# Expert token lists built one at a time inside the experts' stage, and causal masks over the two diagonal tiles

### What does this kernel compute?

```python
causal = jnp.tril(jnp.ones((T, T), dtype=bool))          # T = 256
att = jnp.where(causal, att, -jnp.inf)
att = jax.nn.softmax(att, axis=-1)
...
scores = jax.nn.sigmoid(x @ gate_weight.T)               # 8192 tokens x 16 experts
capacity = math.ceil(n / E * TOP_K)                      # 1024
topk_score, topk_ids = jax.lax.top_k(scores.T, capacity)
xg = x[topk_ids]
gate = jax.nn.silu(jnp.einsum('ecd,efd->ecf', xg, Wg))
up = jnp.einsum('ecd,efd->ecf', xg, Wu)
out = jnp.einsum('ecf,edf->ecd', gate * up, Wd)
out = out * topk_score[..., None]
y = jnp.zeros((n, d), x.dtype).at[topk_ids.reshape(-1)].add(out.reshape(-1, d))
```

### What does the change do?

Two parts. The mask of the causal layer is written over the first and the third tile of 128 columns alone (the two on the diagonal), and the middle tile gets scores only; the token layers keep their masks. The choice of tokens and the experts become one block: the bisection and the prefix sums stay ahead, and then the lists are made one expert at a time. The first two lists and the tables of a third stand ahead of the first expert; the others are made inside the experts' loop, the tables on VectorE in four steps, one behind each part of an expert's weighing, and the 64 matmuls on TensorE between an expert's gate/up products and the next one's transposes. The multiply that GpSimd made for one of two experts is now VectorE's. The list's PSUM region is the free part of the banks of the down product.

```diff
+        def pe_mask(ph, dst, mask):
+            part = lambda x: x[:, 0:SCOLS]
+            if ph is not tok:
+                part = lambda x: x[:, 0:SCOLS].rearrange("p (x c) -> p x c", c=P)[:, 0:3:2, :]
+            nc.tensor.matmul(part(dst), eyeb[:], part(mask), start=True, stop=ph is not tok)
...
-            nc.tensor.matmul(dst[:, 0:SCOLS], eyeb[:], maskb[:, masks, :], start=True, stop=False)
+            pe_mask(ph, dst, maskb[:, masks, :])
...
-        choose(nc, a, sd, ids_d, N, CAP)
-        experts(nc, a, xs, ids_d, out, N, CAP)
+        route(nc, a, xs, sd, ids_d, out, N, CAP)
...
+        ps_cnt, ps_tr = ps_x[0], ps_g
+        ps_id = [x[:, 2 * D:2 * D + 64] for x in ps_y]
...
             for u in U:
-                load(u, u)
+                weights(u, u)
+            for u in U:
+                keep_ids(0, u)
+                load_ids(0, u)
             with sp.Fori(0, E // 2 - 1) as i:
                 for u in U:
-
+                    keep_ids(i + 1, u)
                     sp.wait_ge(y_st, (i * 2 + u + 1) * (16 * G))
-                    load(i * 2 + u + 2, u)
+                    load_ids(i + 1, u)
+                    weights(i * 2 + u + 2, u)
...
+            def table_step(j, u, k):
+                grid = [P, NBLK, SEG, 32]
+                lane = iotab[:].unsqueeze(1).unsqueeze(1).to_broadcast(grid)
+                part = lambda w: hlT[:, w, :, bass.ds((j * 2 + u) * SEG, SEG)].unsqueeze(3).to_broadcast(grid)
+                if k == 0:
+                    dve.wait_ge(idp_ok[u], j + 1)
+                    lo = oh_lo[u][:].rearrange("p (c s) w l -> p c s w l", s=SEG)
+                    nc.vector.tensor_tensor(lo[:, :, :, 0, :], lane, part(1), ALU.is_equal).then_inc(oc[u], 1)
+                if k == 1:
+                    hi = oh_hi[u][:].rearrange("p (c s) l -> p c s l", s=SEG)
+                    nc.vector.tensor_tensor(hi, lane, part(0), ALU.is_equal).then_inc(hi_ok[u], 1)
+                if k == 2:
+                    dve.wait_ge(oc[u], j * 2 + 1)
+                    nc.vector.tensor_tensor(oh_lo[u][:, :, 1, :], oh_lo[u][:, :, 0, :],
+                                            tileb[:].unsqueeze(2).to_broadcast([P, NTILE, 32]), ALU.mult).then_inc(oc[u], 1)
+                if k == 3:
+                    dve.wait_ge(oc[u], j * 2 + 2)
+                    nc.vector.tensor_scalar(oh_lo[u][:, :, 0, :], oh_lo[u][:, :, 0, :], partc[:], None,
+                                            ALU.mult).then_inc(oh_ok[u], 1)
...
-            def weigh(e, u):
+            def weigh(e, u, table=None):
                 for k in range(NX):
                     dve.wait_ge(y_ps, e * NX + k + 1)
...
                     last.then_inc(y_ok, 1)
-            read_xT(0)
-            with dve.Fori(0, E // 2 - 1) as i:
+                    if table is not None:
+                        table_step(table, 1 - u, k)
+
+            def pair(i, tables):
                 for u in U:
                     hidden(i * 2 + u)
+                    read_ids(i + 1, u)
                     read_xT(i * 2 + (u + 1))
-                    weigh(i * 2 + u, u)
+                    weigh(i * 2 + u, u, i + (1 + u) if u < tables else None)
+            for k in range(4):
+                table_step(0, 0, k)
+            for k in range(4):
+                table_step(0, 1, k)
+                if k == 1:
+                    read_ids(0, 0)
+            for k in range(4):
+                table_step(1, 0, k)
+                if k == 1:
+                    read_ids(0, 1)
+            read_xT(0)
+            with dve.Fori(0, E // 2 - 2) as i:
+                pair(i, 2)
+            pair(E // 2 - 2, 1)
...
+            def ids(j, u):
+                pe.wait_ge(y_ok, (j * 2 + (u - 2)) * NX + 1 if not isinstance(j, int) or j else 1)
+                pe.wait_ge(oh_ok[u], j + 1)
+                pe.wait_ge(hi_ok[u], j + 1)
+                pe.wait_ge(idi_ok[u], j + 1)
+                for t in range(NTILE):
+                    last = nc.tensor.matmul(ps_id[u][0:32, 0:64], oh_hi[u][:, t, :],
+                                            oh_lo[u][:, t].rearrange("p w l -> p (w l)"),
+                                            start=(t == 0), stop=(t == NTILE - 1))
+                last.then_inc(idp_ok[u], 1)
+
-            def down(i, u):
+            def down(i, u, listed=True):
                 e = i * 2 + u
+                if listed:
+                    pe.wait_ge(idi_ok[u], i + 3)
...
+            ids(0, 0)
+            ids(0, 1)
             transposes(0, 0)
             with pe.Fori(0, E // 2 - 1) as i:
                 gate_up(i, 0)
+                ids(i + 1, 0)
                 transposes(i, 1)
                 down(i, 0)
                 gate_up(i, 1)
+                ids(i + 1, 1)
                 transposes(i + 1, 0)
                 down(i, 1)
```

More of the change, by code:

```diff
@@ L503, in pe_scores1 @@
             dst = bank[s][h % 4]
-            nc.tensor.matmul(dst[:, 0:SCOLS], eyeb[:], maskb[:, masks, :], start=True, stop=False)
+            pe_mask(ph, dst, maskb[:, masks, :])
             for t, (c0, f0, w) in enumerate(qcols):
                 last = nc.tensor.matmul(dst[:, c0:c0 + w], qT[s][:, h, t * P:(t + 1) * P],
-                                        kT[s][:, h, f0:f0 + w], start=False, stop=(t == T - 1))
+                                        kT[s][:, h, f0:f0 + w], start=False,
+                                        stop=(t == T - 1), skip_group_check=ph is not tok)
             ph.inc(last, "sc1", s)
@@ L521, in pe_scores2 @@
             dst = bank[s][h % 2]
-            nc.tensor.matmul(dst[:, 0:SCOLS], eyeb[:], mseq[s][:] if ph is tok else maskb[:, 3, :], start=True, stop=False)
+            pe_mask(ph, dst, mseq[s] if ph is tok else maskb[:, 3, :])
             for t, (c0, f0, w) in enumerate(kcols):
                 last = nc.tensor.matmul(dst[:, c0:c0 + w], kT[s][:, h, t * P:(t + 1) * P],
-                                        qT[s][:, h, f0:f0 + w], start=False, stop=(t == T - 1))
+                                        qT[s][:, h, f0:f0 + w], start=False,
+                                        stop=(t == T - 1), skip_group_check=ph is not tok)
             ph.inc(last, "sc2", s)
@@ L1517, in _, with route @@
                 causal_layer(pe, tensor_causal, car)
-def choose(nc, a, sd, ids_d, N, CAP):
+def route(nc, a, xs, sd, ids_d, out, N, CAP):
     SEG = P // E
@@ L1530, in choose @@
     NTILE = SEG * NBLK
-    HI = CAP // 32
+    G = CAP // P
+    HALF = 512
+    NHALF = CAP // HALF
+    y_out = out.rearrange("b s d -> (b s) d")
+    U = (0, 1)
     with ExitStack() as ctx:
-        sb = lambda name, shape, dt: ctx.enter_context(nc.sbuf_tensor("sel_" + name, shape, dt))
         sem = Semaphores(nc)
[L1535 to L1565, removed]
@@ new lines, in route @@
+        sel = lambda name, shape, dt: ctx.enter_context(nc.sbuf_tensor("sel_" + name, shape, dt))
+        sc = sel("sc", [P, LEN], F32)
+        same = sel("same", [P, P], F32)
+        before = sel("before", [P, P], F32)
+        bits = sel("bits", [P, 30], I32)
+        iota = sel("iota", [P, 32], F32)
+        iotab = sel("iotab", [P, 32], BF16)
+        partc = sel("partc", [P, 1], F32)
+        tilec = sel("tilec", [P, NTILE], F32)
+        tileb = sel("tileb", [P, NTILE], BF16)
+        thr = sel("thr", [P, 1], F32)
@@ new lines, in route @@
+        cand = sel("cand", [P, 1], F32)
+        cnt = sel("cnt", [P, 1], F32)
+        flag = sel("flag", [P, 1], F32)
+        junk = sel("junk", [P, LEN], F32)
+        gt = sel("gt", [P, LEN], F32)
+        eq = sel("eq", [P, LEN], F32)
+        scan = sel("scan", [P, LEN], F32)
+        ones = sel("ones", [P, LEN], F32)
+        cnts = sel("cnts", [P, 4], F32)
+        slot = sel("slot", [P, LEN], I32)
+        part_i = sel("part_i", [P, LEN], I32)
+        hilo = sel("hilo", [P, 2, LEN], F32)
@@ new lines, in route @@
+        hlT = sel("hlT", [P, 2, NBLK, P], BF16)
+        oh_hi = [sel(f"oh_hi{u}", [P, NTILE, 32], BF16) for u in range(2)]
+        oh_lo = [sel(f"oh_lo{u}", [P, NTILE, 2, 32], BF16) for u in range(2)]
+        ids_f = [sel(f"ids_f{u}", [32, 32], F32) for u in range(2)]
+        ids_i = [sel(f"ids_i{u}", [32, 32], I32) for u in range(2)]
+        sb = lambda name, shape, dt: ctx.enter_context(nc.sbuf_tensor("exp_" + name, shape, dt))
+        eye = sb("eye_x", [P, P], F32)
+        wg = [sb(f"wg{u}", [P, 2, FF], F32) for u in U]
@@ new lines, in route @@
+        wu = [sb(f"wu{u}", [P, 2, FF], F32) for u in U]
+        wd = [sb(f"wd{u}", [P, FC, D], F32) for u in U]
+        idx = [sb(f"idx{u}", [P, G], I32) for u in U]
+        xg = [sb(f"xg{u}", [P, G, XROW], F32) for u in U]
+        xT = sb("xT", [P, 2, CAP], F32)
+        hid = sb("hid", [P, NHALF, FC, HALF], F32)
+        sg = [sb(f"sg{u}", [P, HALF], F32) for u in U]
+        yb = [sb(f"yb{u}", [P, G, D], F32) for u in U]
+        ps_x = [ctx.enter_context(nc.psum_tensor(f"ps_x{i}", [P, 512], F32)) for i in range(2)]
```

(334 more changed lines are left out.)

1 line of the change is left out of this document (removed).

### What did one profiled run look like?

How to read it: one execution, slowest core, us unless ns; L and a number is a source line. 1 busy time by engine, 2 the same in 40 slices (tenths; PEclk the granted TensorE clock), 3 DMA queues, 4 the chain that set the end, 5 groups by cost and what they waited for, 6 DMA issues and landing times. The chain is left out here.

```text
span 5667.3 us, 119255 instructions
## 1 busy us (share of the span) xinstructions
PE 5117.5 (90%) x41810; PEld 4014.3 (71%) x41810; DVE 3504.7 (62%) x8939; ACT 2573.6 (45%) x5128; POOL 1120.5 (20%) x1056
## 2 busy tenths in 40 slices
PE   0799999999999999999999999699999822899999
PEld 0578777777778777778777777477777612677777
DVE  6566666666666666666666666577777577222222
ACT  0355555555555555555555555355555500111111
POOL 6111111111111111111111111000000002333343
PEclk9999999999999999999999999899999956999999
DMA  6544444444444444444444444244444200333332
GB/s 104 102 96 93 86 98 94 103 94 95 86 96 96 103 92 95 87 94 97 103 94 95 87 96 95 68 90 92 95 96 92 70 6 6 98 65 82 85 86 40
DMA packets 1283993, 488.96 MB, mean 86 GB/s; under 512 B 1086531, under 2 KB 1270560, under 8 KB 1283872
## 3 DMA queue, kind: packets, MB, share of 16 engines
q1 hardware_dynamic: 1256224, 450.68, 36.5%
q0 software_dynamic: 27648, 36.72, 4.1%
HBM read 162.87 MB, written 60.28 MB: 39 GB/s over the span
## 5 line engine op out<-in xcount | busy, mean ns | idle before, releaser
L754 ACT ACTIVATE pT<-banks 128x384 f32<-128x384 f32 x1920 | 924.9, 491 | 785.4 <-PE banks L524 785.0
L972 DVE TENSOR_REDUCE mx<-banks 128x4 f32<-128x768 f32 x768 | 719.0, 949 | 293.6 <-PE banks L506 293.5
L1155 POOL TENSOR_TENSOR rstd<-ve,half 128x2 f32<-128x2 f32 x288 | 218.8, 760 | 3069.5 <-DVE ve L881 3069.5
L504 PE MATMUL banks<-maskb,eyeb 128*128 128x384 bf16 x1920 | 633.8, 330 | 52.2 <-DMA qkT<-stack 25.3
L506 PE MATMUL banks<-qkT 128*128 128x192 bf16 (+2 forms) x3840 | 634.6, 247 | 0.0
L524 PE MATMUL banks<-qkT 128*128 128x192 bf16 (+2 forms) x3840 | 632.3, 247 | 0.0
L622 PE MATMUL banks<-w,pT 128*128 128x192 f32 x3072 | 554.5, 330 | 0.0
L622 PEld LDWEIGHTS banks<-w,pT 128*128 128x128 f32 x3072 | 492.7, 190 | 42.4 <-issue 21.9
L522 PE MATMUL banks<-mseq,eyeb 128*128 128x384 bf16 x1536 | 501.4, 326 | 10.0 <-DMA qkT<-mrT 5.7
L608 PE MATMUL banks<-nT,w 128*128 128x256 f32 x1920 | 473.3, 383 | 7.2 <-DMA b<-in_b 3.1
L1915 PE MATMUL ps_g<-exp_xT,exp_wg 64*128 64x512 f32 x1152 | 476.0, 594 | 1.0 <-ACT exp_xT L1829 1.0
(11 more groups left out here) (202 smaller groups left out, 8909.9 us busy)
## 6 DMA issues: line engine op xcount, KB each, us to landing
hcur<-hbuf SPq DMA_DIRECT2D x164, 192.0 KB, 2.6
resid<-hbuf SPq DMA_DIRECT2D x160, 192.0 KB, 2.5
amb<-am_d SPq DMA_DIRECT2D x130, 192.0 KB, 3.0
hbuf<-hout SPq DMA_DIRECT2D x128, 192.0 KB, 2.0
exp_wg<-in_ewg SPq DMA_DIRECT2D x16, 768.0 KB
exp_wu<-in_ewu SPq DMA_DIRECT2D x16, 768.0 KB
exp_wd<-in_ewd SPq DMA_DIRECT2D x16, 576.0 KB
xs<-xr SPq DMA_DIRECT2D x32, 272.0 KB, 2.2
```

Source lines behind the costliest of these rows:

```text
L504: nc.tensor.matmul(dst[:, 0:SCOLS], eyeb[:], maskb[:, masks, :], start=True, stop=False)
L754: ph.inc(nc.scalar.activation(pT[s][:, h % NPT, :], bank[s][h % 2][:, 0:SCOLS], ACT.Exp, scale=SCALE), "p", s)
L972: last = nc.vector.tensor_reduce(mx[s][:, :, at].rearrange("p t h -> p h t"), src[:, :, 0:SCOLS].rearrange("p h (t k) -> p h t k", t=T), A ...
```

### How fast was the old version?

| | before |
|---|---|
| median of 3 runs | 5709.36 us (5707.49 to 5717.35) |
| profiled execution | 5669.09 us, span 5667.3 us |
| TensorE busy over the span | 5117.5 us (90%), mean granted clock 0.969 |
| VectorE, ScalarE, GpSimd busy | 3504.7, 2573.6, 1120.5 us |
| 4000 to 4500 us (causal layer): TensorE, VectorE, ScalarE busy | 475.71, 369.56, 289.07 us; granted clock 1.00 |
| exponential of one head (L754), mean | 491 ns |
| 4525 to 4645 us (bisection, prefix sums): TensorE, VectorE busy | 23.41, 74.36 us; granted clock 0.52 |
| 4648 to 4832 us (lists): TensorE, VectorE, GpSimd busy | 49.14, 130.60, 56.54 us; granted clock 0.61 |
| 4832 to 5667 us (experts): TensorE, VectorE, GpSimd busy | 816.07, 199.99, 311.36 us; granted clock 0.99 |

### Faster or slower?

Change in run time: -2.6%.

The changed kernel took 5558.73 us (median of 4 runs, 5555.9 to 5561.22) against 5708.42 us (4 runs, 5701.23 to 5717.35) before: a ratio of 0.9737, 95% interval 0.9722 to 0.9751, or 150 us less. The range (5530 to 5600) and the likeliest time (5562) held.

What follows compares the result with a forecast made beforehand. TensorE was taken to bound the causal layer and the experts' stage, with only the lists running between the stages. Masks 30 plus lists off the path 149 minus lists among experts 32 gave 147 us, 5562 us; range 5530 to 5600.

Steps and rivals of the forecast that it cites:

- The lists off the path: Between the stages: one list instead of all ahead of the first gather, last read at about 4660.6 not 4809.8, 149 us gained.
- The way from there to the first transposed rows: Between the list's read and the first expert's transpose: left unchanged at 22 us.
- The lists inside the experts' stage: Experts' stage: 14 lists move onto TensorE, which bounds it, costing 20 to 40 us, taken as 32.
- The table steps fit into VectorE's time: Experts' stage: a 2.29 us step and some 0.5 us of weighing fit into a 3.9 us down product step.
- The strongest way to slower: Experts' stage: GpSimd's gathers and scatters stretch table steps to 5.70 us, masks bring nothing, about 5760 us; slower 0.02.
- The masks: Causal layer: 768 mask matmuls each lose 128 columns, 0.054 us apiece, 42 us at most, taken as 30 us gained.
- the discount on the 42 us: Causal layer: 42 us cut to 30, with ScalarE's exponential at 0.49 of 0.65 us and VectorE busy three quarters.

### Why was the prediction right in its total, and which terms were off?

The time fell because the making of 14 of the 16 experts' lists left the path between the stages. Before, VectorE and TensorE built all lists in turns of 20.15 us for two experts while no expert ran, and 183.6 us passed from the first table to the first expert's transposed rows; after, 32.3 us. That is 151.3 us, and 23.4 us came back as a longer experts' stage, which leaves 128. With only this part of the change the kernel took 5571.76 us against 5698.69, 127 us less; with only the masks 5681.91, 17 us less.

- **The lists off the path: forecast 149 us, measured 151.3.** Ahead of the first list's read the prediction named four table steps, one list's matmuls and two steps of the next table, 12.7 us; one behind the other these terms (7.6, half of 5.70, and 4.6 us) add up to 15.0, so 12.7 holds only if the matmuls run at the same time as the two steps. They did (3.57 us at a granted clock of 0.50), and the whole came to 12.0. The way from there to the first transposed rows, forecast as unchanged at 22 us, took 20.3.
- **The lists inside the experts' stage: forecast 32 us, measured 23.4.** This term was probably too large. The prediction took 5.70 us for two lists, from a stretch with a granted clock of 0.65, or 40 us for 14 lists, halved this to 20 for twice the rate, and chose 32 between them. A list took 3.57 us where the granted clock was 0.50 and 2.04 us where it was 1.00, so not half, and all 14 in the experts' stage kept TensorE busy for 28.6 us. That the stage grew by 5 us less is within what it varies by itself: from 863.8 to 875.2 us in four profiled executions with the experts' code of before (893.0 to 894.6 in three with the lists inside), so the cost lies between 18 and 31 us. A fifth execution with the code of before, of 835.4 us, is left out of this, because it alone lacks the pauses of TensorE that are told at the end.
- **The table steps fit into VectorE's time.** That held: a step is 2.28 us, a part of the down product 3.9, and the idle time ahead of the down product is 0.8 us in all, as before.
- **The strongest way to slower did not happen.** The table steps were to be stretched to 5.70 us by GpSimd's scatters, as its multiply had stretched one before. They stayed at 2.28 us. It went the other way: the scatters were stretched by the steps, from 1.57 to 2.15 us on average. GpSimd has that time to spare: with the steps moved out of the scatters' way these were back at 1.57 us and the kernel took 5555.09 us, a ratio of 0.9749 to the kernel before (0.9732 to 0.9765) where the changed kernel has 0.9737 (0.9722 to 0.9751).
- **The masks: forecast 30 us, measured 17.** The step that failed is the discount on the 42 us that 768 masks of 0.054 us are worth to TensorE alone. VectorE's three quarters of busy time looked like enough slack, but its share is an average over a turn. While the heads run, VectorE has a block of copies between two row maxima, and TensorE comes back to the bank that those maxima must free. With the masks over two tiles TensorE's wait there grew from 0.3 to 0.8 us a turn (one sequence) and took back 0.5 of the 1.3 us that 24 masks are worth. The proof is the same change with row maxima over 32 keys of each tile, which leaves no wait for them: then the masks shorten a turn by 1.02 us (26.56 to 25.54) instead of 0.53 (27.05 to 26.52), and the kernel by 33 us (5690.39 to 5656.92) instead of 17. Of the other 0.3 us some 0.1 is a longer wait for ScalarE's exponentials; the rest stays open.

So the closeness of the total owes something to chance: 13 us too much for the masks stand against 9 too much for the cost of the lists and 2 too little for the lists' gain. The three measured terms, 17 + 151.3 - 23.4, add up to 145 us where the timed runs show 150; single executions of one kernel differ by more than that.

### What carries over to other kernels?

A preparation that is made for all items before the first item starts should be priced by the first item alone: what moves behind it costs only what it adds to the engine that bounds the later stage, and at the clock of that stage, not at the lower one of the stage it leaves. A cut on the busiest engine is worth its full time only as long as no second engine must free a buffer in the same stretch; read the wait for that buffer in the trace, not the second engine's share. Compare stages over two profiled executions of the kernel before, as one alone hid 35 us here.

### What did the runs show of the hardware?

VectorE's table steps hold up GpSimd's indirect DMA instructions. In the timeline of the changed kernel, VectorE and GpSimd:

```profile
4990.38 2.28 DVE L1767 TENSOR_TENSOR sel_oh_hi<-sel_iotab,sel_hlT 128x2048 bf16<-128x2048 bf16 x1
...
4990.56 3.54 POOL L1657 DMA_INDIRECT out<-exp_yb,exp_idx  x1 [0.30 <-DVE exp_yb L1805]
...
5000.65 1.55 POOL L1657 DMA_INDIRECT out<-exp_yb,exp_idx  x1 [0.31 <-issue]
```

The scatter that began inside a step ended 1.44 us after that step's end (4992.66 to 4994.10), nearly the 1.55 us that one takes alone: it waited for all of the step. The whole trace says the same: the 39 scatters that began inside one of the three steps with two inputs in SBUF took 2.85 to 3.59 us each, the 13 that began inside the short fourth step 2.05 to 2.07, and the other 76 took 1.55 to 1.62. Among these are 13 that began inside VectorE's product of gate and up (L1796), which has one of its two inputs in PSUM. The Trainium skill, SBUF — State Buffer, sections "Who interferes with whom" and "Summary: rules for kernel authors", has a rule for this: a VectorE instruction with two SBUF inputs contends with a GpSimd instruction that reads SBUF, and whichever comes second waits for the whole of the first. The trace agrees, with 3.54 against 1.55 us. The first of these sections infers that such a two-input VectorE instruction leaves the writing of DMA descriptors alone; for these scatters, which also read a list of row numbers from SBUF, the measured 2 us decide.

TensorE also pauses in the experts' gate and up products, up to 2.6 us at a time, at nearly the same part of 13 or 14 of the 16 experts. Seven of the eight profiled executions, of all kernels, have these pauses, a second one of the kernel before among them; the eighth, the execution of the kernel before whose page was shown, has none, and its experts' stage took 835.4 us against 870.9 in the second one of the same kernel. Part of the price is clock: in the changed kernel TensorE was busy for 1.48 of the 3 us from 5021 us on, and in the next 3 us its granted clock was 0.51. With the table steps moved away from the scatters the pauses stayed, so the slowed scatters are not their cause; and the kernel before has no lists' matmuls there, so those are not the cause either. The queues of the changed kernel from 4924.87 to 5035 us, with two such experts, carry data alone (packets, MB, share of 16 engines); the queues of the kind "instruction", of which the whole trace has two, do not appear:

```profile
q0 software_dynamic: 3072, 3.80, 20.9%
q1 hardware_dynamic: 1248, 4.34, 10.4%
```

So code being loaded does not show as the cause; what it is stays open.
